# The GNN weights, biases and node mask come transposed from the host, and the start of the kernel is put in another order

**Profiler page.** The page is one execution under the profiler, slowest core; times in us unless marked ns, Lnnn a source line. Parts: engine busy times, 40 slices in busy tenths (PEclk is TensorE's granted clock), DMA queues, the critical chain, the costliest instruction groups (busy, mean ns, idle before and its releaser), DMA issues.

```text
span 865.1 us, 15778 instructions
## 1 busy us (share of the span) xinstructions
PE 802.8 (93%) x4562; PEld 663.2 (77%) x4562; DVE 727.0 (84%) x2309; ACT 522.4 (60%) x1032; POOL 481.8 (56%) x496
## 2 busy tenths in 40 slices
PE   6999999999999999999999999979989999999292
PEld 4777787887887788788778778858879999998130
DVE  4789989989989998998998998995958888877098
ACT  5676776785776686677577577545434454554064
POOL 3366527535634733732752653552777777777464
PEclk9999999999999999999999999997989999999697
DMA  9425100300300210210130000012223443331494
GB/s 299 115 77 180 60 1 32 116 1 26 119 4 17 84 49 10 84 56 0 43 106 1 32 20 1 25 49 61 79 84 103 121 116 108 95 94 63 123 315 147
DMA packets 77214, 67.40 MB, mean 78 GB/s; under 512 B 8833, under 2 KB 63021, under 8 KB 77132
## 3 DMA queue, kind: packets, MB, share of 16 engines
q1 hardware_dynamic: 68336, 49.42, 19.3%
q0 software_dynamic: 8704, 16.93, 5.5%
q10 hardware_dynamic: 92, 0.04, 0.0%
HBM read 44.12 MB, written 23.28 MB: 78 GB/s over the span
## 4 chain that ended last, share of the span: by engine, by line
PE 76%; DVE 10%; POOL 4%; SPq 3%; issue 3%; DMA 1%; ACT 1%; POOLq 0%; ACTq 0%; DVEq 0%
PE bank L570 10%; PE bank L572 10%; PE bank L571 10%; PE bank L600 8%; PE bank L597 8%; PE bank L790 4%; PE bank L617 4%; PE bank L754 3%; PE bank L670 2%; PE bank L671 2%; PE bank L657 2%; POOL result L549 2%; PE bank L743 2%; SPq L339 2%; PE bank L742 2%
## 5 line engine op out<-in xcount | busy, mean ns | idle before, releaser
L451 POOL TENSOR_TENSOR halves<-h,halves 128x512 fp32r<-128x512 f32 x80 | 103.6, 1296 | 196.9 <-ACT halves L812 196.2
L466 POOL DMA_INDIRECT dispatched<-payload,slots x128 | 129.8, 1014 | 48.8 <-issue 35.8
L864 ACT ACTIVATE r_sb<-bank,bias_rz 128x512 f32<-128x512 f32 x80 | 54.8, 684 | 113.0 <-PE bank L572 113.0
L918 ACT ACTIVATE adj_raw<-bank 128x512 f32<-128x512 f32 x72 | 43.0, 597 | 104.4 <-PE bank L745 100.4
L812 ACT ACTIVATE halves<-bank 128x256 fp32r<-128x256 f32 (+1 forms) x188 | 92.9, 516 | 9.4 <-PE bank L762 8.4
L570 PE MATMUL bank<-halves,w_hh_hi 128*128 128x512 f32 x240 | 95.3, 397 | 1.4 <-POOL halves L451 1.4
L572 PE MATMUL bank<-halves,w_hh_hi 128*128 128x512 f32 x240 | 95.0, 396 | 0.0
L571 PE MATMUL bank<-halves,w_hh_lo 128*128 128x512 f32 x240 | 94.8, 395 | 0.0
L444 POOL TENSOR_TENSOR norm<-norm,exponent 128x4 f32<-128x4 f32 x48 | 60.4, 1258 | 55.4 <-DVE norm L968 32.7
L597 PE MATMUL bank<-edges_all,halves 128*128 128x512 f32 x320 | 89.7, 402 | 0.0
L880 ACT ACTIVATE n_sb<-t_sb,cols 128x256 f32<-128x256 f32 x160 | 72.6, 501 | 27.4 <-DVE t_sb L1151 26.9
(11 more groups left out here) (227 smaller groups left out, 2303.4 us busy)
## 6 DMA issues: line engine op xcount, KB each, us to landing
adj_raw<-in_adj SPq DMA_DIRECT2D x16, 1024.0 KB, 5.1
adj_raw<-dispatched SPq DMA_DIRECT2D x120, 65.0 KB
payload<-in_L_ffn_w SPq DMA_DIRECT2D x8, 512.0 KB, 4.1
edges_all<-result SPq DMA_DIRECT2D x16, 256.0 KB, 4.1
dispatched<-payload,slots POOLq DMA_INDIRECT x128, 2.3
adj_raw<-result SPq DMA_DIRECT2D x8, 256.0 KB, 4.4
payload<-result SPq DMA_DIRECT2D x8, 256.0 KB, 4.5
out_x<-adj_raw SPq DMA_DIRECT2D x8, 256.0 KB, 2.4
```

Of the source, the lines that this page charges most:

```text
L451: pool.tensor_tensor(h_lo[s], h[s][:, :], h_hi[s].bitcast(FP32), ALU.subtract).then_inc(h_lo_ready, 1)
L466: pool.indirect_dma_start(out=dispatched[:, :], out_offset=bass.IndirectOffsetOnAxis(ap=slots[s][:, n:n + 1], axis=0), in_=payload[s][:, n ...
```

**Timings so far.**

| | before |
|---|---|
| median of 3 runs | 865.59 us (865.1 to 867.25) |
| the profiled execution's own time | 866.87 us |
| its span | 865.1 us |
| TensorE matmul busy | 802.8 us (93%) |
| VectorE busy | 727.0 us (84%) |
| ScalarE busy | 522.4 us (60%) |
| GpSimd busy | 481.8 us (56%) |

**Reference program.**

```python
# x (16, 512, 128), adj (16, 512, 512), weight (5, 128, 128), w_ih and w_hh (384, 128)
h = layernorm(x)
A = (adj != 0)
for l in range(5):
    m = einsum('bnd,de->bne', h, weight[l])
    agg = einsum('bij,bid->bjd', A, m)
    h = gru_cell(agg, h, w_ih, w_hh, b_ih, b_hh)
x = x + h * nodemask[..., None]
xn = layernorm(x)
# mixture of 16 experts, F = 256, the two best by gate, softmax of their logits
moe = sum over the two of topk_w * (relu(xn @ w1[e] + b1[e]) @ w2[e] + b2[e])
x = x + layernorm(xn + moe) * gamma + beta
```

**Modification.** The host hands over `weight` as (e, l, d), `w_ih` and `w_hh` transposed, the biases as (f, 3) and the mask as (p, columns). They are loaded from ScalarE's queue straight into the layout in which they are used; the weights lie for a while in the end of the room of the expert weights. The transposes and the copies out of PSUM are gone. VectorE makes the first edges directly behind the statistics, normalises the second graph itself, and reads the columns after that. Three fusions are split ahead of step 0, the fourth in step 0 and the last in steps 2 and 3.

```diff
-        weight_raw = [r_sb[:, l * D:(l + 1) * D] for l in range(4)] + [z_sb[:, 0:D]]
-        weightT = [n_sb[:, l * D:(l + 1) * D] for l in range(4)] + [z_sb[:, D:2 * D]]
-        w_ih_raw = t_sb[:, 0:3 * D].rearrange("p (g e) -> p g e", g=3)
-        w_hh_raw = xfT[:, 0:3 * D].rearrange("p (g e) -> p g e", g=3)
-        w_ihT = d_sb[:, 0:3 * D]
+        table = sb("table", [P, 1])
+        first_room = w2_parts[:, E * FC - 8:E * FC, :, :].rearrange("p c i d -> p (c i d)").bitcast(FP32)
+        weightT = first_room[:, 0:L * D].rearrange("p (l d) -> p l d", l=L)
+        w_ihT = first_room[:, L * D:(L + 3) * D]
+        w_hhT = first_room[:, (L + 3) * D:(L + 6) * D]
...
-        fused_bank = [ps_t, ps_in, ps_post, ps_r, ps_z]
+        fused_bank = [ps_r, ps_z, ps_t, ps_post, ps_post]
...
-            sp.dma_start(x1[:, 0:S * C, :], x_rows[:, 0:S * C, :]).then_inc(loaded_x0, 16)
-            sp.dma_start(r_sb[:, :].rearrange("p (l e) -> p l e", l=4), weight[0:4, :, :].rearrange("l d e -> d l e")).then_inc(loaded_weights, 16)
-            sp.dma_start(weight_raw[4], weight[4, :, :]).then_inc(loaded_weights, 16)
-            sp.dma_start(w_ih_raw, w_ih.rearrange("(g f) e -> f g e", f=D)).then_inc(loaded_weights, 16)
-            sp.dma_start(w_hh_raw, w_hh.rearrange("(g f) e -> f g e", f=D)).then_inc(loaded_weights, 16)
+            for s in range(S):
+                sp.dma_start(x1[:, s * C:(s + 1) * C, :], x_rows[:, s * C:(s + 1) * C, :]).then_inc(loaded_x0[s], 16)
...
-            pe.wait_ge(ident_ready, 1)
-            pe.wait_ge(loaded_rows, 48)
-            nrow = 2 * 3 + B * C
-            pe.transpose(ps_agg[:, 0:nrow], rows[:, :], ident[0:nrow, 0:nrow]).then_inc(w_transposed, 1)
-            pe.wait_ge(loaded_weights, 64)
-            for i in range(3):
-                pe.transpose(ps_in[:, i * D:(i + 1) * D], w_ih_raw[:, i, :], ident[:, :])
-                last = pe.transpose(ps_hn[:, i * D:(i + 1) * D], w_hh_raw[:, i, :], ident[:, :])
-            for l in range(L):
-                last = pe.transpose((ps_r if l < 4 else ps_z)[:, (l % 4) * D:(l % 4 + 1) * D], weight_raw[l], ident[:, :])
-            last.then_inc(w_transposed, 1)
...
+                if first and k == S:
+                    pe.wait_ge(w_lo_ready, 5)
+                    fuse(L - 1)
...
+            pe.wait_ge(loaded_weights, 32)
+            for l in range(L - 1):
+                fuse(l)
+            pe.wait_ge(ident_ready, 1)
             transpose_prepared(0, 0)
-            pe.wait_ge(w_copied, 4)
-            for l in range(2):
-                fuse(l)
+            pe.wait_ge(edges_ready[0], 1)
+            aggregate(0, 0, 0)
+            pe.wait_ge(w_lo_ready, 3)
+            hidden_gates(0, 0)
             pe.wait_ge(h_hi_ready, 1)
             transpose_prepared(0, 1)
-            for l in range(2, L):
-                fuse(l)
-            pe.wait_ge(edges_ready[0], 1)
-            aggregate(0, 0, 0)
-            pe.wait_ge(w_lo_ready, L + 1)
-            hidden_gates(0, 0)
...
-            act.dma_start(rows[0:3, :], b_ih.rearrange("(g f) -> g f", f=D)).then_inc(loaded_rows, 16)
-            act.dma_start(rows[3:6, :], b_hh.rearrange("(g f) -> g f", f=D)).then_inc(loaded_rows, 16)
-            act.dma_start(rows[6:6 + B * C, :], nodemask.rearrange("b (c p) -> (b c) p", p=P)).then_inc(loaded_rows, 16)
+            act.dma_start(w_ihT, w_ih).then_inc(loaded_weights, 16)
+            act.dma_start(weightT, weight).then_inc(loaded_weights, 16)
+            act.dma_start(w_hhT, w_hh).then_inc(loaded_hidden, 16)
+            act.dma_start(cols[:, 0:3], b_ih).then_inc(loaded_rows, 16)
+            act.dma_start(cols[:, 3:6], b_hh).then_inc(loaded_rows, 16)
+            act.dma_start(cols[:, 6:6 + B * C], nodemask).then_inc(loaded_rows, 16)
+
+            def fused_hi(l):
+                act.wait_ge(w_fused, l + 1)
+                copy(w_fused_hi[:, l, :], fused_bank[l][:, 0:3 * D]).then_inc(w_hi_ready, 1)
...
+                if first and k in (0, S + 1):
+                    fused_hi(L - 2 if k == 0 else L - 1)
...
-            act.wait_ge(loaded_x0, 16)
+            act.wait_ge(consts_set, 4)
+            act.activation(table[:, :], exponent[:, 0:1], ACT.Sigmoid)
+            act.wait_ge(loaded_hidden, 16)
+            copy(w_hh_hi[:, :], w_hhT).then_inc(w_hi_ready, 1)
+            fused_hi(0)
             prep_norm(0, 0)
-            act.wait_ge(w_transposed, 2)
-            copy(w_hh_hi[:, :], ps_hn[:, 0:3 * D]).then_inc(w_hi_ready, 1)
-            prep_norm(0, 1)
             prepared(0, 0, 0)
-            for l in range(L):
-                act.wait_ge(w_fused, l + 1)
-                copy(w_fused_hi[:, l, :], fused_bank[l][:, 0:3 * D]).then_inc(w_hi_ready, 1)
-                if l == 1:
-                    prepared(0, 1, 1)
+            for l in range(1, 3):
+                fused_hi(l)
             act.wait_ge(bias_ready, 1)
             split_agg(0)
+            prepared(0, 1, 1)
...
+                if first and k in (0, S + 1):
+                    fused_lo(L - 2 if k == 0 else L - 1)
                 extras(g, k, "b", first, last)
 
-            v.wait_ge(loaded_x0, 16)
+            def fused_lo(l):
+                v.wait_ge(w_hi_ready, l + 2)
+                v.tensor_tensor(w_fused_lo[:, l, :], fused_bank[l][:, 0:3 * D], w_fused_hi[:, l, :].bitcast(FP32), ALU.subtract).then_inc(w_lo_ready, 1)
 
             for s in range(S):
+                v.wait_ge(loaded_x0[s], 16)
                 prep_stats(0, s)
                 prep_moments(0, s)
-            v.wait_ge(w_transposed, 1)
-            v.tensor_copy(cols[:, :], ps_agg[:, 0:2 * 3 + B * C]).then_inc(bias_ready, 1)
-            v.wait_ge(w_transposed, 2)
-            v.tensor_copy(w_ihT, ps_in[:, 0:3 * D]).then_inc(w_copied, 1)
-            v.tensor_copy(n_sb[:, :], ps_r[:, :]).then_inc(w_copied, 1)
-            v.tensor_copy(weightT[4], ps_z[:, 0:D]).then_inc(w_copied, 1)
-            v.wait_ge(bias_ready, 1)
-            v.tensor_tensor(bias_rz[:, :], cols[:, 0:2], cols[:, 3:5], ALU.add).then_inc(w_copied, 1)
-            v.wait_ge(w_hi_ready, 1)
-            v.tensor_tensor(w_hh_lo[:, :], ps_hn[:, 0:3 * D], w_hh_hi[:, :].bitcast(FP32), ALU.subtract).then_inc(w_lo_ready, 1)
             v.wait_ge(loaded_adj[0], 16)
             make_edges(0, 0, slice(0, C)).then_inc(edges_ready[0], 1)
+            v.wait_ge(w_hi_ready, 1)
+            v.tensor_tensor(w_hh_lo[:, :], w_hhT, w_hh_hi[:, :].bitcast(FP32), ALU.subtract).then_inc(w_lo_ready, 1)
+            fused_lo(0)
             prepared(0, 0, 0)
-            for l in range(L):
-                v.wait_ge(w_hi_ready, l + 2)
-                v.tensor_tensor(w_fused_lo[:, l, :], fused_bank[l][:, 0:3 * D], w_fused_hi[:, l, :].bitcast(FP32), ALU.subtract).then_inc(w_lo_ready, 1)
-                if l == 1:
-                    prepared(0, 1, 1)
+            v.wait_ge(rstd1_ready, S)
+            for c in range(C):
+                last = v.tensor_scalar(xn[1][:, c, :], x1[:, C + c, :], norm1[1][:, c, 1:2], norm1[1][:, c, 0:1], ALU.mult, ALU.add)
+            last.then_inc(xn_ready[1], 1)
+            fused_lo(1)
+            v.wait_ge(loaded_rows, 48)
+            v.tensor_tensor(bias_rz[:, :], cols[:, 0:2], cols[:, 3:5], ALU.add).then_inc(bias_ready, 1)
+            fused_lo(2)
             split_agg(0)
+            prepared(0, 1, 1)
             v.wait_ge(loaded_adj[1], 16)
             make_edges(0, 1, slice(0, C)).then_inc(edges_ready[1], 1)
...
+    laid = dict(inputs)
+    laid["nodemask"] = np.asarray(inputs["nodemask"]).reshape(-1, P).T
+    laid["L0_gnn_weight"] = np.asarray(inputs["L0_gnn_weight"]).transpose(2, 0, 1)
+    for name in ("L0_gnn_w_ih", "L0_gnn_w_hh"):
+        laid[name] = np.asarray(inputs[name]).T
+    for name in ("L0_gnn_b_ih", "L0_gnn_b_hh"):
+        laid[name] = np.asarray(inputs[name]).reshape(3, D).T
     arrays, args = {}, []
     for name in _INS:
-        a = np.ascontiguousarray(inputs[name])
+        a = np.ascontiguousarray(laid[name])
```

More of the change, by code:

```diff
@@ L31, in build @@
     B, N, D = x.shape
-    L = weight.shape[0]
+    L = weight.shape[1]
     E, _, F = w1.shape
@@ L72, in build @@
         pad = sb("pad", [P, ROW])
-        rows = sb("rows", [2 * 3 + B * C, P])
         cols = sb("cols", [P, 2 * 3 + B * C])
@@ L182, in build @@
         loaded_weights = sem("loaded_weights")
+        loaded_hidden = sem("loaded_hidden")
         loaded_rows = sem("loaded_rows")
         loaded_consts = sem("loaded_consts")
-        loaded_x0 = sem("loaded_x0")
+        loaded_x0 = [sem(f"loaded_x0{s}") for s in range(S)]
         loaded_x = sem("loaded_x")
@@ L192, in build @@
         ident_ready = sem("ident_ready")
-        w_transposed = sem("w_transposed")
-        w_copied = sem("w_copied")
         w_fused = sem("w_fused")
@@ L205, in build @@
         ht_hi_ready, ht_lo_ready = sem("ht_hi_ready"), sem("ht_lo_ready")
```

(38 more changed lines are left out.)

**Outcome.** Run time stayed within half a per cent, up by 0.38%.

The changed kernel takes 868.72 us, the median of 20 runs (865.85 to 870.69), against 865.46 us for the kernel before (861.63 to 869.50, 20 runs): a ratio of 1.0038, 95% interval 1.0024 to 1.0052. It is slower by 3.3 us. The profiled run of the changed kernel, with a span of 864.3 us, is one of the three fastest of its 20, and its gain lies behind the steps; so the two spans are not compared, but the places in the two traces where work starts.

A forecast was written before the change was run, and what follows sets the result against it. TensorE bounds most of the span, but step 1's wait for beta's landing sets when the steady state begins. Minus 0.3 us for the queue plus 0 to 0.4 us for the fuse, about zero: 865.2 us, range 863.0 to 867.0.

The forecast's parts named there:

- the wait that was expected to hide the quicker start: Step 1, VectorE before its first split of a transposed state: steps 0 and 1 begin 3 to 5 us sooner, VectorE waits that much longer.
- a longer wait with the same end: Step 1: VectorE waits 3 to 5 us longer at the same place; the sum gave this no cost.
- the sum: Whole kernel: minus 0.3 us for the queue, plus 0 to 0.4 us for the fuse, about zero.
- beta, the last of the small constants: SyncE's queue at the start: gate weights go to another queue in longer rows, saving 0.3 us; bias pieces may take it back.
- the late fusion: Behind the wait of step 1: one fuse of about 0.4 us moves there, costing 0 to 0.4 us as TensorE partly waits for GpSimd.
- The way named as the strongest to a slower kernel: Start: tiny bias rows hold queues up 2 us, late fuse delays the chain 0.7 us, giving 868.3 us; slower by over 0.3%: 0.06.

**Why the prediction was wrong.**

Forecast were 865.2 us, a range of 863.0 to 867.0 us, and most likely no change; measured were 868.72 us, 3.3 us slower than before. In short: the wait that was expected to hide the quicker start did hide it, and made the kernel slower besides, because TensorE stood idle behind it for 6.5 us and then worked for 6 us at half its clock. In the traces that accounts for 2.7 of the 3.7 us by which the last step is late; in the whole times only part of it can be seen.

- **That the start would be 3 to 5 us quicker and one wait would hide it: right.** Step 0's sigmoid came 4.05 us sooner, at 19.31 instead of 23.36 us (2.6 us sooner than in a second trace whose code is the same up to there, so the size is uncertain by some 1.5 us). VectorE then waited 7.0 us instead of 2.2 us for the constants in step 1, and that wait ended about where it had ended before (33.5 instead of 33.0 us). With the wait moved one step on, to the first place that needs the data, the changed kernel took 859.82 us and the kernel before 863.32 us: the quicker start is worth 3.5 us by the medians and 2.5 us by the last steps of the two traces, and this wait hid it.

- **That a longer wait with the same end costs nothing: wrong, and by the traces this is the main cause.** This is the step that failed: the sum had no term for the extra 3 to 5 us of waiting. But TensorE's idle stretch grew from 1.7 to 6.5 us behind it; its granted clock fell from 1.00 (2.4 GHz) to 0.50 (1.2 GHz) at about 30 us, and came back to 1.00 only between 40 and 41 us. The matmuls behind the wait were 0.43 us apart instead of 0.23 us, and the way from the end of the wait to the first sigmoid of step 2 took 7.52 us instead of 4.78 us: 2.74 us of the 3.68 us by which the last step is late. Where extra matmuls, whose results are never read, filled most of the idle stretch, the clock stayed at 1.00 and the way took 4.77 to 4.78 us in three kernels. With seven fp32 matmuls and nothing else changed, the last step was 1.02 us late instead of 3.68 us and the kernel took 867.19 us, 1.6 us above its kernel before instead of 3.3 us.

- **What a page says of it.** The Trainium skill, page "TensorE: Matmul & The Clock Gate", section "HAM oscillation — how this bites in real kernels", describes matmul bursts that start at the lower clock because TensorE stood waiting for a DMA between them. The trace agrees: the 6.5 us in which TensorE stood behind beta's load were followed by matmuls at a granted clock of 0.50. By the section "Wait — 56ns, not 53.3ns?" of the same page of the Trainium skill, back-to-back matmuls of 512 columns start 426.7 ns apart at the lower clock and 215.7 ns at the higher. The trace agrees with the first (0.43 us) and has 0.23 us for the second, which is the value used here.

- **That beta, the last of the small constants, would land 0.3 us sooner: wrong in sign.** VectorE's first work behind the wait, the split of a transposed state, started 0.46 us later, though beta was issued 1.1 us sooner; it took 4.7 us to land instead of 3.1 us. One reason is that the quicker start also frees the third expert piece sooner: SyncE issued it at 29.27 us, right behind beta, instead of 33.55 us. With that piece held back until the constants had landed, beta took 4.0 us. The other 0.9 us stays open.

- **That the late fusion costs 0 to 0.4 us: right.** TensorE began the next matmuls 0.35 us after the fusion that was moved behind the wait (43.04 against 42.69 us), and the lag grew by 0.34 us from step 2 to step 4.

- **The sum.** The clock's 2.74 us, beta's 0.46 us and the fusion's 0.34 us make 3.54 us at step 4; the last step is 3.68 us late, and the medians are 3.3 us apart. The way named as the strongest to a slower kernel, tiny bias rows that hold the queues up by 2 us and the fusion for 868.3 us, came near in time by chance and was not the mechanism: the issue of the gate weights, behind which SyncE's queue stood, took 15.16 instead of 14.95 us.

- **What stays open.** The price of the clock is shown in the traces of six kernels, and only weakly in whole times: the three kernels with TensorE kept busy took 868.27, 868.65 and 867.19 us, the two with the idle stretch 868.72 and 868.91 us. Set against their kernels before, that is 2.4 us on average and 3.4 us, so the whole times give back about 1 us of the 2.7 us. In one of the three the constants landed late, and in another the whole start was 0.7 us late. The one at 868.65 us is 1.25 us late at the last step and 3.3 us slower in the median. The rest goes with a lower clock behind the steps: its runs had a mean granted clock of 0.968, those of the kernel before 0.972, and its trace shows 1.00 up to the last steps; why was not found. The parts of the change (the new layouts, the order of the first edges, the late fusions) were not run alone, so what each is worth is not shown.

**What to carry to other kernels.**

Before making a start quicker, ask which wait comes next and whether its end moves; where it does not, try the wait at the first place that needs the data (here that alone turned 3.3 us lost into 6.0 us gained). A longer wait is not free even where it ends at the same time: if TensorE stands behind it, the clock of what follows can fall, so read the granted clock in the stretch behind every idle stretch that a change lengthens.

**What the runs showed that was not expected.**

The lag that the first 50 us set was carried through 75 steps almost without change: 3.54 us at step 4 and 3.68 us at the last step in the changed kernel, 1.05 and 1.02 us with the seven fp32 matmuls. Behind the steps the runs scatter by more than any of these terms: the kernel before alone ranges from 861.63 to 869.50 us, and the last long wait of TensorE for results was 17.0 us in its trace and 13.4 us in that of the changed kernel. This scatter goes with the granted clock: of 25 runs of the kernel before, the fastest (861.11 us) had a mean clock of 0.976 and the slowest (869.86 us) 0.966, and over all of them time and clock are correlated at -0.87.
